# Layers 2 and 3 of a four-layer kernel in one block, with channel 0's strip loaded during layer 2

**Profile.** How to read it: one execution, slowest core, us unless ns; L and a number is a source line. 1 busy time by engine, 2 the same in 40 slices (tenths; PEclk the granted TensorE clock), 3 DMA queues, 4 the chain that set the end, 5 groups by cost and what they waited for, 6 DMA issues and landing times. The chain is left out here.

```text
span 2388.6 us, 40600 instructions
## 1 busy us (share of the span) xinstructions
PE 2338.0 (98%) x12514; PEld 2028.2 (85%) x12515; DVE 929.2 (39%) x1814; ACT 604.2 (25%) x873; POOL 651.3 (27%) x583
## 2 busy tenths in 40 slices
PE   8999999999999999999979999999999979999999
PEld 7778888888888888888868888888888869999998
DVE  6753333333333333333131121212111137777776
ACT  3332222222222212222121111111111124444443
POOL 2201111111111111111061240605000036666665
PEclk9999999999999999999989999999999989999999
DMA  5612333333322322333354343444333357777775
GB/s 185 215 61 81 90 86 85 89 85 89 89 78 78 85 66 69 89 85 87 110 159 132 112 152 95 134 128 134 92 101 92 92 181 257 257 263 257 255 259 187
DMA packets 252941, 313.06 MB, mean 131 GB/s; under 512 B 149924, under 2 KB 173029, under 8 KB 252901
## 3 DMA queue, kind: packets, MB, share of 16 engines
q1 hardware_dynamic: 94532, 194.10, 25.2%
q10 hardware_dynamic: 152736, 101.21, 14.7%
q0 software_dynamic: 5632, 17.24, 2.1%
HBM read 208.44 MB, written 104.04 MB: 131 GB/s over the span
## 5 line engine op out<-in xcount | busy, mean ns | idle before, releaser
L1525 PE MATMUL p_x<-w_hi,x_hi 128*128 x1040 | 405.7, 390 | 13.5 <-DVE x_lo L1478 13.5
L1526 PE MATMUL p_x<-w_lo,x_hi 128*128 x1040 | 405.3, 390 | 0.0
L1527 PE MATMUL p_x<-w_hi,x_lo 128*128 x1040 | 405.3, 390 | 0.0
L1149 PE MATMUL p_out<-x_hi,m_hi 128*128 128x512 f32 x1024 | 404.1, 395 | 0.0
L1151 PE MATMUL p_out<-x_hi,m_lo 128*128 128x512 f32 x1024 | 399.3, 390 | 0.0
L1150 PE MATMUL p_out<-x_lo,m_hi 128*128 128x512 f32 x1024 | 399.0, 390 | 0.0
L1525 PEld LDWEIGHTS p_x<-w_hi,x_hi 128*128 128x128 f32 x1040 | 195.7, 188 | 54.4 <-issue 13.7
L1526 PEld LDWEIGHTS p_x<-w_lo,x_hi 128*128 128x128 f32 x1040 | 195.8, 188 | 40.7
L1527 PEld LDWEIGHTS p_x<-w_hi,x_lo 128*128 128x128 f32 x1040 | 195.7, 188 | 40.7
L1151 PEld LDWEIGHTS p_out<-x_hi,m_lo 128*128 128x128 f32 x1024 | 192.2, 188 | 41.4
L1149 PEld LDWEIGHTS p_out<-x_hi,m_hi 128*128 128x128 f32 x1024 | 192.5, 188 | 37.1
(11 more groups left out here) (305 smaller groups left out, 3971.0 us busy)
## 6 DMA issues: line engine op xcount, KB each, us to landing
x_dram<-x_out ACTq DMA_DIRECT2D x258, 256.0 KB, 3.0
x_raw<-x_dram SPq DMA_DIRECT2D x132, 256.0 KB, 2.8
x_raw<-xt_dram SPq DMA_DIRECT2D x64, 512.0 KB, 6.3
x_sb<-x_dram SPq DMA_DIRECT2D x64, 512.0 KB, 5.1
out_dram<-out_sb ACTq DMA_DIRECT2D x64, 512.0 KB, 2.7
t_raw<-kpad_dram SPq DMA_DIRECT2D x64, 384.0 KB, 3.7
t_raw<-kpad_dram SPq DMA_DIRECT2D x64, 320.0 KB, 4.4
w_raw<-w2t_dram POOLq DMA_DIRECT2D x32, 512.0 KB, 4.1
```

Of the source, the lines that this page charges most:

```text
L1149: pe.matmul(out, w_hi, v_hi, start=start, stop=False)
L1525: pe.matmul(out, x_hi[:, k, :], hi, start=(k == 0), stop=False)
L1526: pe.matmul(out, x_hi[:, k, :], lo, start=False, stop=False)
L1527: last = pe.matmul(out, x_lo[:, k, :], hi, start=False, stop=(k == KB - 1))
```

**Timings so far.**

| what | value |
|---|---|
| time, median of 3 (lowest, highest) | 2389.85 us (2387.75, 2390.38) |
| profiled execution: time, span | 2390.16 us, 2388.6 us |
| TensorE busy | 2338.0 us, 98% of the span |
| VectorE, ScalarE, GpSimd busy | 929.2, 604.2, 651.3 us |
| a 256 KB store of layer 2, issue to landing | 3.0 us (median) |
| a 512 KB load of x in layer 3, issue to landing | 5.1 us (median) |
| a strip's two loads (384 and 320 KB), issue to landing | 3.7 and 4.4 us (medians) |

**Computes.**

```python
x = x + L0(x, ...)   # dense layer with gated low-rank experts
x = x + L1(x, ...)   # dense layer with one low-rank adapter per batch

# layer 2: each batch takes one of 8 whole weight matrices
x = x + einsum('bsi,boi->bso', x, weight[adapter_ids])

# layer 3: per channel h a causal convolution of length 1024, then a mask by length
kf = rfft(K, n=2 * L); uf = rfft(x, n=2 * L)        # K: (64 channels, L = 1024)
y = irfft(uf * kf[None], n=2 * L)[..., :L] + x * D[:, None]
x = x + y * (arange(L) < length[:, None])[:, None, :]
```

**Modification.** The two layers become one block. Layer 3's first strip buffer with its split parts, the mask and the index row get memory beside layer 2's; its x buffer takes the place of layer 2's raw weights, and the rest lies where layer 2's split weights were. In PSUM layer 3 uses layer 2's four tensors. SyncE loads strip 0 after its regular loads of layer 2, and GpSimd makes the index row and splits the strip after its last weights. ScalarE raises a semaphore, `all_stored`, when it has waited for the last stores of layer 2, and SyncE's loads of x wait for it; from then on strip n + 1 goes ahead of x for channel n + 2.

```diff
-def layer2_phase(nc, keep, across, io):
+def layers23_phase(nc, keep, across, io):
         w_raw = sb("w2_raw", [P, 4, D])
+        x_sb = raw_under(nc, "x3_sb", [P, XS, D])
...
+        t_raw = [sb("t_raw0", [P, TQ])]
+        t_parts = [both(nc, "t0", [P, TQ], ctx)]
+        iota_l = sb("iota_l", [P, D])
+        mask = sb("mask", [P, D])
...
+        t_raw.append(after_weights("t_raw1", [P, TQ]))
+        t_parts.append(both_after("t1", [P, TQ]))
+        out_sb = after_weights("out_sb", [P, XS, D])
...
+        p_u = p_out[2]
+        p_y = [p_out[3], p_out[0]]
+        p_m = [p_out[1][:, i * HALF:(i + 1) * HALF] for i in range(2)]
...
                 with sp.Fori(0, FULL // 2 + 1) as i:
                     load(2 * i, 0)
                     load(2 * i + 1, 1)
+                load_t(0, 0)
                 taken = slots_taken(sp)
                 for s in range(FULL + 2, SLOTS):
                     with sp.If(taken > s):
                         load(s, s % 2)
+
+                sp.wait_ge(all_stored, 1)
+                load_channel(0, 0)
+                load_channel(1, 1)
+                with sp.Fori(0, STEPS // XS - 1) as i:
+                    for n in range(XS):
+                        load_t(XS * i + n + 1, (n + 1) % 2)
+                        load_channel(XS * i + n + 2, (n + 2) % XS)
...
             def _(pool):
                 pool.sem_inc(w_chunk, 4)
+                pool.sem_inc(t_ready, 2)
...
                         with pool.If(count > 2 * i + par):
                             expert(2 * i + par, par)
+                pool.iota(iota_l[:], [[1, D]], base=0, channel_multiplier=0, ...)
...
+                with pool.Fori(0, STEPS // 2) as i:
+                    split(2 * i, 0, i + 1)
+                    split(2 * i + 1, 1, i + 1)
...
                         take(s, s % 2, s // 2 + 1)
                         act.wait_ge(stored[s % 2], 32 * (s // 2 + 2))
+                act.sem_inc(all_stored, 1)
...
                 pe.sem_inc(slot_done, 1)
+                pe.sem_inc(y_done, 2)
...
-def layer3_phase(nc, keep, io):
```

**Estimate beforehand.** TensorE runs without gaps around the passage from layer 2 to layer 3, so only shortening that passage counts. 3.5 + 1.1 + 0.8 = 5.4 us gave 2384.4 us, range 2382.4 to 2387.2; faster by over 0.2% was given 0.62.

**After the run.** New time over old: 0.9976, so close to no change.

In nine runs each the changed kernel took 2383.76 us (2382.13 to 2388.25) and the kernel before 2388.46 us (2387.75 to 2393.19). The ratio is 0.9976 (that of the two medians alone 0.9980), with a 95% interval of 0.9966 to 0.9987: faster by 0.13% to 0.34%. The profiled execution of the changed kernel took 2383.76 us, with a span of 2382.2 us.

A forecast was written before the change was run, and what follows sets the result against it.

The forecast's parts named there:

- The wait for the split: TensorE's stop between layer 3's second transpose and first convolution, on channel 0's strip: should vanish, 3.5 us.
- two stops of TensorE at the border: Between layer 2's last matmul and the first convolution: 9.80 us for channel 0's x, 3.50 us for its strip's split.
- The wait for x: TensorE's stop after layer 2's last matmul: a semaphore replacing the block barrier should save about 1.1 of 1.7 us.
- its own rival: After the stores branches fill the time and the clock rises late: only 3.5 us, 2386.3 us; within 0.2% given 0.35.
- The clock: In layer 3's first convolution: with no pause after the second transpose the clock may rise earlier, worth 0.8 us.
- The sum: Whole kernel: 3.5 + 1.1 + 0.8 = 5.4 us less, so 2384.4 us.
- the second and the third term: At the layer border: 1.1 us from the shorter wait for x, and 0.8 us from the clock's earlier rise.
- What the early split costs layer 2: Late layer 2: the early split lies on GpSimd, idle there; layer 3's period does not change.

**Why the prediction was right in sum and wrong in two terms.**

The main cause of the measured gain is that channel 0's strip is loaded and split during layer 2. Putting only the strip's load back to its old place took the time to 2390.12 us, 1.0002 of the kernel before; keeping the early strip and putting the block border back left it at 2383.59 us, 0.9975 of it (the changed kernel: 0.9976). The merged block is worth next to nothing by itself.

- **The wait for the split, forecast at 3.5 us.** Right: from the second transpose to the first convolution it is 1.97 us instead of 5.46, so 3.49 us less. Nothing else stood behind that wait: in the changed kernel VectorE's last part for channel 0 was ready at 1937.89, 1.70 us before the second transpose ended. The forecast counted two stops of TensorE at the border; there is a third, 3.03 us between the two transposes, on VectorE's split of channel 0 (u_lo), which the change leaves as it was.
- **The wait for x, forecast 1.1 us shorter.** This step failed. The wait fell by 0.26 us, and the load's distance from the store by only 0.11 us; the rest came from the load itself, after which the transpose began in 3.37 us instead of 3.52. The forecast took the block border for most of the 1.7 us between the stores' landing and the load, against its own rival, that branches fill it and that the clock rises no earlier. In its first half the rival was right. In the changed kernel 1.50 us still lie between the stores' landing and the load. ScalarE's tests for slots that this input does not have still take 0.96 us (1927.76 to 1928.72), and raising `all_stored` and setting six counters the next 0.45 us: `all_stored` is raised behind the tests, and the load also waits for `straight`, the semaphore that frees x buffers, which is set last of the six. With the border put back the load was issued 0.09 us later; with SyncE waiting on the stores themselves it came 1.48 us earlier.
- **What the branches cost.** The chain of the changed kernel has gaps of 0.11 and 0.12 us at those tests, and one of 0.41 us, whose cause no run here shows. The Trainium skill (Advanced Engine Details and Errata, Control Flow Timing) gives a compare-and-branch about 108 ns. The short gaps are near that figure.
- **The clock, forecast at 0.8 us.** The mechanism was right, the size was off: the first convolution took 6.82 us instead of 8.55, so 1.73 us. The clock falls to 0.50 (1.2 GHz) in the wait for x, with or without the change. In the kernel before, the convolution came behind one more pause, of 3.50 us, and ran at 0.50 for its first 5.1 us; without that pause the clock is at 1.00 (2.4 GHz) from about 1.8 us after its start. That the pause is the cause was tried: with the strip's load put back late, the convolution took 8.77 us, and with 12 needless transposes filling 2.21 us of the pause besides, 6.21 us in the one execution of that kernel. The Trainium skill (TensorE: Matmul & The Clock Gate, Part 1) says that the clock has these two levels and follows how busy TensorE has been recently; these runs agree.
- **The sum.** The errors of the second and the third term, 0.84 us too much and 0.93 us too little, cancel: 5.4 us was forecast and the border became 5.49 us shorter. That the sum came out is luck in these two terms. In the medians the gain is 4.7 us (2388.46 to 2383.76), in the means 5.6 us (2389.67 to 2384.06), with an interval of 0.13% to 0.34%, which does not place it against the bound of 0.2%.
- **What the early split costs layer 2.** Nothing that shows in the time, as forecast: from 1500 to 1921 us TensorE is busy all the time in both traces, and layer 3's remaining 436 us are the same to 0.05 us.

**What to carry to other kernels.**

At a change of stage, look for the input that depends on nothing that the old stage still computes, and load and prepare it there: here that was the whole gain, and it needed memory beside the old stage's, not the merged block. Before a barrier is removed for its time, read in the chain of waits what the engine that gives the release does between the last landing and the release: here tests and counter settings took 1.4 us, and the border 0.1. A second pause of TensorE soon after a long one can cost more than its length, as the clock that fell in the first rises later: here 3.49 us of wait drew 1.73 us after it.

**What was not expected of the hardware.**

An earlier start was half given back. When SyncE waited for the stores itself, so that the load of x was issued 1.48 us sooner after them, the border became only 0.66 us shorter: the load took 0.39 us longer, and the first convolution 0.42 us longer, though TensorE did the same work ahead of it, at the same distances. That the earlier start caused either is not shown: the load took as long, 3.72 us, in the kernel with the early strip and the block border put back, where it was not issued sooner. The first convolution took 6.82 us in the changed kernel, 6.85 with the border put back and 7.24 with SyncE waiting itself, so the clock's rise is not fixed to the work's start; what sets it within that range stays open.

GpSimd's early split slowed VectorE. The timeline of the changed kernel in layer 2, of both engines:

```profile
1903.47 3.23 POOL L1534 TENSOR_TENSOR t_lo<-t_raw,t_hi 128x1408 fp32r<-128x1408 f32 x1
```

```profile
1904.77 3.01 DVE L1655 TENSOR_TENSOR x_lo<-x_raw,x_hi 128x1024 fp32r<-128x1024 f32 x1 [2.62 <-ACT x_hi L1547]
...
1915.61 1.23 DVE L1655 TENSOR_TENSOR x_lo<-x_raw,x_hi 128x1024 fp32r<-128x1024 f32 x1 [2.67 <-ACT x_hi L1547]
```

VectorE's subtraction takes 1.23 us by itself. Begun while GpSimd's was running, it took 3.01 us and ended 1.08 us after GpSimd's did (1907.78 against 1906.70). In the other two kernels with the early strip it took 3.39 and 3.55 us and ended 1.08 and 1.09 us after GpSimd's. The Trainium skill (SBUF — State Buffer, SBUF: two separate sides) says that the two engines share a pair of ports, and that a VectorE instruction with two inputs in SBUF waits to the end of a GpSimd instruction that reads SBUF and began first. The rows agree: from GpSimd's end it takes about the 1.23 us of a whole subtraction. It cost nothing here: TensorE is busy for all of the 20 us around it (1900 to 1920).
